# A 512-step recurrence on one core: the Wx products of the last block made in two parts of eight steps

## The chip, the cores and the metric

The kernel runs on one core of one Trainium2 chip; the other cores are idle. A core has TensorE (PE in the profile: matmuls; its weight loads are listed as PEld), VectorE (DVE), ScalarE (ACT), GpSimd (POOL) and SyncE (SP, which here only starts DMAs). The engines run their own instruction streams in order and meet at semaphores. The metric is the device time of one execution in microseconds (us), as the median of several.

## The reference, cut to what matters

```python
# B = 32 sequences, SEQ = 512 steps, D = H = 512
def L0(x, y, w0):                       # y is cond
    ys = y / sqrt(512)
    d = rsqrt(einsum('bi,io->bo', ys * ys, w0 * w0) + 1e-8)
    return einsum('bsi,io->bso', x * ys[:, None, :], w0) * d[:, None, :]

def L1(x, h0, Wx, Wh, b):               # h0 is cond
    xw = einsum('ntd,dh->nth', x, Wx) + b
    step = lambda h, xw_t: tanh(xw_t + h @ Wh)      # 512 steps, one after the other
    return all_h

x1  = x + L0(x, cond, w0)
out = x1 + L1(x1, cond, Wx, Wh, b)
```

Two big products (x with w0, x1 with Wx) can be made for many steps at once. The product h @ Wh cannot: each of its 512 steps needs the tanh of the step before.

## The kernel before, in words

Time is cut into 32 blocks of 16 steps (`NB`, `STEPS`). A tile holds 128 partitions of the features and, along the free dimension, 16 steps x 32 sequences = 512 columns; the 512 features are four such chunks (`c` for the output, `k` for the input). Block n's steps run in `window(n)`, and every engine has its own `window(n)`, written out by hand as a loop over the step t. There is no scheduler: the order in the file is the order on each engine. In the rest of the text the blocks are counted from 0, so the last is block 31 and the one ahead of it is block 30; "step 7" is t = 7 of the block at hand.

**One step.** TensorE makes the chain of 16 float32 matmuls (`chain`, L766: h_t as weights, Wh streaming, 128 columns each, four column groups of 32 side by side) into a PSUM bank z, on top of x @ Wx, which VectorE has put there (`seed`, L533). ScalarE takes the tanh in two halves (`tanh`, L292), VectorE transposes the two halves into h_t (L548), and the next chain may start. That loop is serial.

**Beside the steps.** While the loop runs, TensorE fills its time with passes (`tile`, L690). A pass is four matmuls, one for each column group, 128x512 in float16. Each product is made in three passes per (c, k), as high x low, high x high and low x high halves of the operands, so a chunk of 512 features takes 12 passes. `fill(n)` lists the passes of window n in order: y chunks 1 to 3 of block n+1 (36 passes, products with w0, bank `y_ps`), the Wx products of block n+1 (48 passes, bank `xw_ps`), and y chunk 0 of block n+2 (12 passes). `window` makes a chain and then up to `PASSES = 6` of them per step: 96 passes in 16 steps. In block 30 there is no block n+2 and the list ends after 84 passes, 14 steps. In block 31 the list is empty. Where a step has fewer than `WARM = 3` passes, `keep_warm` adds passes into a bank that nobody reads, up to three, except in step 15.

**What the other engines do for block n+1 in window n.** VectorE scales y chunk c out of PSUM (`scale_y`, L512) in steps 0, 2, 4 and 6, placed in its stream after that step's transposes and ahead of the next step's seed. GpSimd adds x to it (`sum_x1`, L362), which gives x1. ScalarE rounds x1 to its high half and scales it (`x1_high`, L306 and L308, two instructions) in steps 1, 3, 5 and 7, right after that step's tanh and ahead of the next. GpSimd takes the low half (`x1_low`, L366). GpSimd's order in a window is: last quarter of the output sum of the block before, then for each c `sum_x1` and `x1_low`, with the first quarter of the block's own output sum (`sum_out`, L383) after c = 1. Out of the Wx banks, ScalarE adds the bias (`add_bias`, L319) in steps 10 to 13 and VectorE transposes into xwb (`turn_xwb`, L517) in steps 11 to 14; the first seed of block n+1 waits for all four. In window 30 every one of these instructions still runs for block 31, while the ones for blocks n+2 and n+3 are gone. xwb holds two blocks, and the Wx products have three banks.

The names that the prediction uses are `window`, `fill`, `xw_chunks`, `y_chunk` and `keep_warm` on TensorE, `scale_y`, `seed`, `turn_xwb` on VectorE, `add_bias`, `x1_high`, `tanh` on ScalarE.

Of the kernel before, what the change touches and what calls it, by code (L numbers as in the profile page):

```python
# [13 lines left out]
G = 32  # L14
NJ = 4
NC = 4
STEPS = 16
QT = 4
NQ = STEPS // QT
PARTS = 2  # L20
PC = NC // PARTS
# [21 lines left out]
def build(nc, x, cond, w0, wx, wh, bias, out):  # L43
# [13 lines left out]
    with ExitStack() as ctx:  # L57
# [132 lines left out]
        def live(m):  # L190
            return 0 <= m < NB
# [15 lines left out]
        def maxed(m):  # L207

            return m if m <= 2 else 2 + STEPS * (m - 2)

        block = ctx.enter_context(nc.Block())

# [57 lines left out]
        def _(act):  # L270
# [39 lines left out]
            def add_bias(m, c):  # L310
                act.wait_ge(xw_done, NC * m + c + 1)
                after(act, xwb_turned, NC * m + c - 1)
                if m == 0:
                    nc.scalar.activation(xwb_t[:, c % 2], xw_ps[c % 3][:, :], ACT.Identity,  # L314
                                         bias=bias_t[:, c, 0:1]).then_inc(xwb_done, 1)
                    return
                if c == 0:
                    act.wait_ge(xw_down_done, m)
                nc.scalar.activation(xwb_t[:, c % 2], xw_ps[c % 3][:, :], ACT.Identity, bias=bias_t[:, c, 0:1],  # L319
                                     scale=xw_down[:, m % 2:m % 2 + 1]).then_inc(xwb_done, 1)  # L320

            def window(n):
                ahead, nxt = n + 2, n + 1
                for t in range(STEPS):
                    tanh(n, t)
                    if n == 0 and t in (0, 2, 4, 6):
                        split_w(1, wx_sb, wx_hi, t // 2, wx_hi_done, 0)
                    if live(nxt) and t in (1, 3, 5, 7):
                        x1_high(nxt, t // 2)
                    if live(ahead) and t in (10, 11, 12, 13):  # L330
                        xs_high(ahead, t - 10)
                    if live(nxt) and t in (10, 11, 12, 13):
                        add_bias(nxt, t - 10)

            act.wait_ge(w0_in, NJ * DMA)
# [90 lines left out]
        def _(dve):  # L426
# [88 lines left out]
            def turn_xwb(m, c):  # L515
                dve.wait_ge(xwb_done, NC * m + c + 1)
                nc.vector.transpose(xwb[:, m % 2, :, G * c:G * c + G],  # L517
                                    xwb_t[:, c % 2].rearrange("p (t b) -> p t b", b=B)).then_inc(xwb_turned, 1)

# [6 lines left out]
            def seed(n, t):  # L526
                if t == 0:
                    dve.wait_ge(xwb_turned, NC * n + NC)
                if STEPS * n + t < 2:
                    dve.wait_ge(z_marked, 2)  # L530
                else:
                    dve.wait_ge(h_done, PARTS * (STEPS * n + t - 1))
                nc.vector.tensor_copy(z[t % 2][:, 0:128], xwb[:, n % 2, t]).then_inc(z_seeded, 1)  # L533

            def window(n):
                far, ahead, nxt = n + 3, n + 2, n + 1
                for t in range(STEPS):
# [20 lines left out]
                    if live(nxt) and t in (11, 12, 13, 14):  # L558
                        turn_xwb(nxt, t - 11)
                    if live(ahead):  # L560
                        if t == 0:
# [124 lines left out]
        def _(pe):  # L686
# [6 lines left out]
            def y_chunk(m, c):  # L693
# [5 lines left out]
                for k in range(NC):  # L699
# [9 lines left out]
                    tile(ps, w0_lo, xs_hi[:, k], c, k, k == 0, False)  # L709
                    yield  # L710
                    tile(ps, w0_hi, xs_hi[:, k], c, k, False, False)
                    yield
                    if c == 0:
                        pe.wait_ge(xs_lo_done, NC * (m - 1) + k + 1)
                    mm = tile(ps, w0_hi, xs_lo[:, k], c, k, False, k == NC - 1)
                    if k < NC - 1:
                        yield
                mm.then_inc(y_done, 1)
                if m > 0:
                    yield  # L720

# [3 lines left out]

            def xw_chunks(m):
                for c, k in XW_PARTS:
                    ps = xw_ps[c % 3]
                    if k == 0:
# [13 lines left out]
                    if c == 0:  # L743
                        pe.wait_ge(x1_hi_done, NC * (m - 1) + k + 1)
                        if m == 1:
                            pe.wait_ge(wx_lo_done, k + 1)
                    tile(ps, wx_lo, x1_hi[:, k], c, k, k == 0, False)
                    yield
                    tile(ps, wx_hi, x1_hi[:, k], c, k, False, False)
                    yield  # L750
                    if c == 0:
                        pe.wait_ge(x1_lo_done, NC * (m - 1) + k + 1)
                    mm = tile(ps, wx_hi, x1_lo[:, k], c, k, False, k == NC - 1)
                    if k == NC - 1:
                        mm.then_inc(xw_done, 1)
                    yield

# [21 lines left out]

            PASSES = 6  # L780
            WARM = 3

# [4 lines left out]
            def fill(n):  # L787
# [5 lines left out]
                if live(ahead):  # L793
                    yield from y_chunk(ahead, 0)

            def window(n):
                products = fill(n)
                for t in range(STEPS):
                    chain(n, t)
                    if t == 2 and live(n + 2):  # L800
                        top_sum(n + 2)
                    filled = 0
                    while filled < PASSES and next(products, True) is None:
                        filled += 1
                    if filled < WARM and t < STEPS - 1:
                        keep_warm(WARM - filled)
                for _ in products:
# [57 lines left out]
```

## Time and profile before

| | |
|---|---|
| time, median of 3 executions | 1173.82 us (1173.81 to 1174.43) |
| the profiled execution's own time | 1174.22 us |
| its span, first to last instruction | 1172.2 us |
| mean granted TensorE clock | 0.996 |
| PE busy | 1141.8 us, 97% |
| DVE / ACT / POOL busy | 728.3 (62%) / 504.1 (43%) / 769.4 (66%) us |
| first chain of block 30, of block 31, last chain | 1103.28, 1137.20, 1164.28 us |

The time is that of the device, the span is what the profile covers; 2.0 us of the profiled execution lie outside the span. A timeline row gives the start, the duration in us, the engine, the line and operation, out<-in, and how many instructions are merged in it; in brackets the idle time of the engine before it and the engine that ended it. Matmuls overlap, so the duration of a row (0.43 for a pass) is longer than the distance to the next one (0.22), and it is the distance that adds up.

### The profile page before, as it was taken

The page shows a single profiled execution, that of the slowest core. Times are in us where ns is not written, and L with a number is a line of the kernel's source. Part 1 is how long each engine was busy: PE and PEld are TensorE (multiplying, and loading weights), DVE is VectorE, ACT ScalarE, POOL GpSimd, SP SyncE. Part 2 cuts the span into 40 slices and gives each one's busy share as a digit, 9 for nine tenths or more (in the row PEclk, how much of TensorE's full clock was granted, in tenths as well). Part 3 has the DMA queues.
Part 4 walks back from the last instruction along what each step waited for, and adds up shares of the span by engine and source line. Part 5 has one row for each costly group of instructions (what it writes and reads, how often), then busy time and mean ns, then how long its engine had stood idle before and what let it go on. Part 6 is the DMA issues. An engine that isn't in the chain of part 4 may idle for free.

```text
span 1172.2 us, 65584 instructions
## 1 busy us (share of the span) xinstructions
PE 1141.8 (97%) x28912; PEld 898.5 (77%) x28912; DVE 728.3 (62%) x2827; ACT 504.1 (43%) x1549; POOL 769.4 (66%) x636
## 2 busy tenths in 40 slices
PE   5889999999999999999999999999999999999997
PEld 1268888888888888888888888888888888888875
DVE  5556666666666666666666666666666666665543
ACT  1354444443444444444444444444444445444431
POOL 0576767766676776677776676777667777667631
PEclk9899999999999999999999999999999999999999
DMA  9412222222222222222222222222222222211111
GB/s 191 72 32 56 73 68 64 60 68 52 70 66 66 59 73 54 62 69 68 58 70 61 59 71 66 66 57 71 57 62 67 69 59 71 57 33 37 40 39 48
DMA packets 148900, 74.58 MB, mean 64 GB/s; under 512 B 15876, under 2 KB 147080, under 8 KB 148616
## 3 DMA queue, kind: packets, MB, share of 16 engines
q1 hardware_dynamic: 148040, 69.34, 24.8%
q8 instruction: 228, 3.74, 1.4%
q10 hardware_dynamic: 576, 1.05, 0.4%
q14 instruction: 56, 0.46, 0.1%
HBM read 36.77 MB, written 33.55 MB: 60 GB/s over the span
## 4 chain that ended last, share of the span: by engine, by line
PE 92%; DVE 2%; POOL 2%; ACT 1%; issue 1%; DMA 1%; SPq 1%; POOLq 0%; DVEq 0%
PE z L766 37%; PE xw_ps L690 28%; PE y_ps L690 27%; DMA bias_r<-in_L_cond_b_dram 1%; POOL xs L373 0%; SPq L248 0%; POOL x_t L362 0%; DVE h_t L548 0%; POOL wx_lo L356 0%; DVE xmax L445 0%; ACT h_r L292 0%; ACT x_hi L306 0%; POOL o_t L383 0%; ACT x_s L308 0%; POOL xs_lo L378 0%
## 5 line engine op out<-in xcount | busy, mean ns | idle before, releaser
L766 PE MATMUL z<-wh_sb,h_t 128*32 128x128 f32 x16384 | 555.0, 273 | 5.4 <-DVE h_t L548 4.2
L766 PEld LDWEIGHTS z<-wh_sb,h_t 128*32 128x32 f32 x16384 | 493.9, 110 | 78.7 <-issue 14.0
L548 DVE STREAM_TRANSPOSE h_t<-h_r 128x64 f32<-128x64 f32 x1024 | 190.1, 224 | 413.3 <-ACT h_r L292 413.3
L292 ACT ACTIVATE h_r<-z 128x64 f32<-128x64 f32 x1024 | 172.8, 220 | 558.3 <-PE z L766 554.6
L366 POOL TENSOR_TENSOR x_lo<-x_s,x_hi 128x512 f16<-128x512 f32 x124 | 144.4, 1164 | 179.4 <-ACT x_s L308 179.4
L383 POOL TENSOR_TENSOR o_t<-h_t,x_t 128x512 f32<-128x512 f32 x128 | 164.0, 1281 | 109.2 <-DVE h_t L548 89.8
L690 PE MATMUL y_ps<-xs_hi,w_hi 128*32 128x512 f16 x2176 | 224.9, 379 | 0.0
L690 PE MATMUL xw_ps<-x_hi,wx_hi 128*32 128x512 f16 x1984 | 211.6, 379 | 0.0
L690 PE MATMUL xw_ps<-x_lo,wx_hi 128*32 128x512 f16 x1984 | 211.6, 379 | 0.0
L690 PE MATMUL xw_ps<-x_hi,wx_lo 128*32 128x512 f16 x1984 | 211.6, 379 | 0.0
L690 PE MATMUL y_ps<-xs_lo,w_hi 128*32 128x512 f16 x1984 | 211.2, 379 | 0.0
L690 PE MATMUL y_ps<-xs_hi,w_lo 128*32 128x512 f16 x1984 | 211.2, 379 | 0.0
L362 POOL TENSOR_TENSOR x_t<-yd,x_t 128x512 f32<-128x512 f32 x124 | 158.6, 1279 | 57.4 <-DVE yd L512 57.4
L373 POOL TENSOR_TENSOR xs<-x_t,ys_s 128x512 f32<-128x512 f32 x124 | 158.4, 1288 | 6.7 <-DVE ys_s L494 1.8
L378 POOL TENSOR_TENSOR xs_lo<-xs,xs_hi 128x512 f16<-128x512 f32 x124 | 143.2, 1166 | 2.2 <-ACT xs_hi L298 0.2
L533 DVE COPY z<-xwb 128x128 f32<-128x128 f32 x512 | 141.2, 276 | 1.1
L439 DVE TENSOR_REDUCE xmax<-x_in 128x1 f32<-128x128 f32 x464 | 125.0, 269 | 0.0
L306 ACT ACTIVATE x_hi<-x_t,x_up 128x512 f16<-128x512 f32 x124 | 89.6, 722 | 49.1 <-POOL x_t L362 46.9
L319 ACT ACTIVATE xwb_t<-xw_ps,bias_t,xw_down 128x512 f32<-128x512 f32 x124 | 96.7, 780 | 14.0 <-PE xw_ps L690 14.0
L690 PEld LDWEIGHTS xw_ps<-x_lo,wx_hi 128*32 128x32 f16 x1984 | 71.8, 97 | 35.3
L690 PEld LDWEIGHTS y_ps<-xs_lo,w_hi 128*32 128x32 f16 x1984 | 71.3, 97 | 35.8
L517 DVE STREAM_TRANSPOSE xwb<-xwb_t 128x512 f32<-128x512 f32 x128 | 85.7, 670 | 11.1 <-ACT xwb_t L314 11.1
(80 smaller groups left out, 873.4 us busy)
## 6 DMA issues: line engine op xcount, KB each, us to landing
out_dram<-o_r SPq DMA_DIRECT2D x512, 64.0 KB, 1.8
x_in<-in_x_dram SPq DMA_DIRECT2D x448, 64.0 KB, 2.3
x_in<-in_x_dram SPq DMA_DIRECT2D x16, 256.0 KB, 10.1
w_sb<-in_L_cond_weight_dram ACTq DMA_DIRECT2D x4, 256.0 KB, 4.7
wx_sb<-in_L_cond_Wx_dram SPq DMA_DIRECT2D x4, 256.0 KB, 9.0
wh_sb<-in_L_cond_Wh_dram SPq DMA_DIRECT2D x4, 256.0 KB, 9.2
cond_r<-in_cond_dram SPq DMA_DIRECT2D x4, 16.0 KB, 3.9
bias_r<-in_L_cond_b_dram SPq DMA_DIRECT2D x1, 2.0 KB
```

Source lines behind the costliest of these rows:

```text
L292: nc.scalar.activation(h_r[:, t % 2, at:at + PW], z[t % 2][:, at:at + PW], ACT.Tanh).then_inc(h_done, 1)
L319: nc.scalar.activation(xwb_t[:, c % 2], xw_ps[c % 3][:, :], ACT.Identity, bias=bias_t[:, c, 0:1], scale=xw_down[:, m % 2:m % 2 + 1]).then_ ...
L362: nc.gpsimd.tensor_tensor(x1_t[:, m % 2, c], yd[:, c % 2], x_t[:, m % 2, c], ALU.add).then_inc(x1_done, 1)
L366: nc.gpsimd.tensor_tensor(x1_lo[:, c], x1_s[:, c % 2], x1_hi[:, c], ALU.subtract).then_inc(x1_lo_done, 1)
L373: nc.gpsimd.tensor_tensor(xs[:, c % 2], x_t[:, m % 2, c], ys_s[:, c:c + 1, :].broadcast_to([128, STEPS, B]), ALU.mult).then_inc(xs_scaled, 1)
L378: nc.gpsimd.tensor_tensor(xs_lo[:, c], cols(xs[:, c % 2]), xs_hi[:, c], ALU.subtract).then_inc(xs_lo_done, 1)
L383: nc.gpsimd.tensor_tensor(o_t[:, q % 2].rearrange("p (t c b) -> p c t b", t=QT, c=NC), h_t[:, QT * q:QT * q + QT].rearrange("p t c b -> p ...
L439: nc.vector.tensor_reduce(xmax[:, t:t + 1], x_in[:, m % NX, t, :], AXIS.X, ALU.max, apply_absolute_value=True).then_inc(x_maxed, 1)
L533: nc.vector.tensor_copy(z[t % 2][:, 0:128], xwb[:, n % 2, t]).then_inc(z_seeded, 1)
L548: nc.vector.transpose(h_t[:, t, PC * part:PC * part + PC].rearrange("p c b -> p (c b)"), h_r[:, t % 2, PW * part:PW * part + PW]).then_inc ...
L690: mm = nc.tensor.matmul(ps[G * j:G * j + G, :], w[:, k, at:at + G], a, start=first, stop=last)
L766: mm = nc.tensor.matmul(z[t % 2][G * j:G * j + G, 0:128], h_t[:, (t - 1) % STEPS, k], wh_sb[:, k, 128 * j:128 * j + 128], start=False, sto ...
```

## The change

The Wx products of the last block are made in two parts. To the code, the second part is a block of number 32 (`NB`): `steps_of`, `cols_of` and `x_block` map block 31 to steps 0 to 7 and "block 32" to steps 8 to 15 of block 31's x1 and xwb. A pass of either part has 256 columns instead of 512. The first part stays in the list of window 30, the second is the whole list of window 31. A pass of 512 columns now counts 2, one of 256 counts 1, and a step's limit is 12 in most windows, 10 in window 30 (five full passes) and 8 in window 31 (eight half passes). `add_bias` and `turn_xwb` handle 256 columns for block 31; those of the second part are added to window 31 in steps 4 (two of them), 5 and 6, and the seed of step 8 of block 31 waits for them. The limit below which `keep_warm` steps in is unchanged in effect.

```diff
+HALF = STEPS // 2
+        def steps_of(m):
+            return slice(0, STEPS) if m < NB - 1 else slice(HALF * (m - NB + 1), HALF * (m - NB + 2))
+        def cols_of(m):
+            return slice(B * steps_of(m).start, B * steps_of(m).stop)
+        def x_block(m):
+            return min(m, NB - 1)
...
@@ ScalarE, add_bias and window
+                size, held = cols_of(m).stop - cols_of(m).start, x_block(m)
                 if c == 0:
-                    act.wait_ge(xw_down_done, m)
-                nc.scalar.activation(xwb_t[:, c % 2], xw_ps[c % 3][:, :], ACT.Identity, bias=bias_t[:, c, 0:1],
-                                     scale=xw_down[:, m % 2:m % 2 + 1]).then_inc(xwb_done, 1)
+                    act.wait_ge(xw_down_done, held)
+                nc.scalar.activation(xwb_t[:, c % 2, 0:size], xw_ps[c % 3][:, 0:size], ACT.Identity, bias=bias_t[:, c, 0:1],
+                                     scale=xw_down[:, held % 2:held % 2 + 1]).then_inc(xwb_done, 1)
...
+                    if n == NB - 1 and t in (4, 5, 6):
+                        if t == 4:
+                            add_bias(NB, 0)
+                        add_bias(NB, t - 3)
@@ VectorE, turn_xwb, seed and window
+                size = cols_of(m).stop - cols_of(m).start
-                nc.vector.transpose(xwb[:, m % 2, :, G * c:G * c + G],
-                                    xwb_t[:, c % 2].rearrange("p (t b) -> p t b", b=B)).then_inc(xwb_turned, 1)
+                nc.vector.transpose(xwb[:, x_block(m) % 2, steps_of(m), G * c:G * c + G],
+                                    xwb_t[:, c % 2, 0:size].rearrange("p (t b) -> p t b", b=B)).then_inc(xwb_turned, 1)
...
+                if n == NB - 1 and t == HALF:
+                    dve.wait_ge(xwb_turned, NC * NB + NC)
...
+                    if n == NB - 1 and t in (4, 5, 6):
+                        if t == 4:
+                            turn_xwb(NB, 0)
+                        turn_xwb(NB, t - 3)
@@ TensorE, y_chunk, xw_chunks, fill and window (in y_chunk every yield becomes yield 2)
             def xw_chunks(m):
+                cost = 2 if m < NB - 1 else 1
...
-                    ps = xw_ps[c % 3]
+                    ps = xw_ps[c % 3][:, 0:cols_of(m).stop - cols_of(m).start]
...
-                    tile(ps, wx_lo, x1_hi[:, k], c, k, k == 0, False)
-                    yield
+                    tile(ps, wx_lo, x1_hi[:, k, cols_of(m)], c, k, k == 0, False)
+                    yield cost
...
-            PASSES = 6
-            WARM = 3
+            FULL, WARM = 12, 3
+            LATE = {NB - 2: 10, NB - 1: 8}
...
+                if n == NB - 1:
+                    yield from xw_chunks(NB)
...
-                    filled = 0
-                    while filled < PASSES and next(products, True) is None:
-                        filled += 1
-                    if filled < WARM and t < STEPS - 1:
-                        keep_warm(WARM - filled)
+                    filled, cost = 0, 1
+                    while cost and filled < LATE.get(n, FULL):
+                        cost = next(products, 0)
+                        filled += cost
+                    if filled < 2 * WARM and t < STEPS - 1:
+                        keep_warm(WARM - filled // 2)
```

What this does to the instruction streams is shown at three places. The first is TensorE in block 30, from the chain of step 5 of the kernel before (z1) into step 6 (z0); y_ps1 is y chunk 3 of block 31, and its last pass, xs_lo by w0_hi, is what `scale_y` of step 6 waits for.

```order
L766 MATMUL z1<-wh_sb,h_t 32x128 x16
L690 MATMUL y_ps1<-xs_hi,w0_lo 32x512 x4
L690 MATMUL y_ps1<-xs_hi,w0_hi 32x512 x4
L690 MATMUL y_ps1<-xs_lo,w0_hi 32x512 x4
L690 MATMUL y_ps1<-xs_hi,w0_lo 32x512 x4
L690 MATMUL y_ps1<-xs_hi,w0_hi 32x512 x4
L690 MATMUL y_ps1<-xs_lo,w0_hi 32x512 x4
L766 MATMUL z0<-wh_sb,h_t 32x128 x16
L690 MATMUL xw_ps0<-x1_hi,wx_lo 32x512 x4
L690 MATMUL xw_ps0<-x1_hi,wx_hi 32x512 x4
L690 MATMUL xw_ps0<-x1_lo,wx_hi 32x512 x4
```

After the change the same stretch of passes lies behind the chains of step 6 (z0) and step 7 (z1):

```order
L791 MATMUL z0<-wh_sb,h_t 32x128 x16
L714 MATMUL y_ps1<-xs_hi,w0_lo 32x512 x4
L714 MATMUL y_ps1<-xs_hi,w0_hi 32x512 x4
L714 MATMUL y_ps1<-xs_lo,w0_hi 32x512 x4
L714 MATMUL y_ps1<-xs_hi,w0_lo 32x512 x4
L714 MATMUL y_ps1<-xs_hi,w0_hi 32x512 x4
L791 MATMUL z1<-wh_sb,h_t 32x128 x16
L714 MATMUL y_ps1<-xs_lo,w0_hi 32x512 x4
L714 MATMUL xw_ps0<-x1_hi,wx_lo 32x256 x4
L714 MATMUL xw_ps0<-x1_hi,wx_hi 32x256 x4
L714 MATMUL xw_ps0<-x1_lo,wx_hi 32x256 x4
```

The last pass of y chunk 3, which stood behind the chain of step 5, now stands behind the chain of step 7, and the Wx passes behind it have half the columns.

The second place is TensorE at the border of blocks 30 and 31, before (the chains of step 15 and of step 0, then passes that only keep the engine busy):

```order
L766 MATMUL z1<-wh_sb,h_t 32x128 x16
L766 MATMUL z0<-wh_sb,h_t 32x128 x16
L690 MATMUL y_ps0<-xs_hi,w0_hi 32x512 x12
L766 MATMUL z1<-wh_sb,h_t 32x128 x16
L690 MATMUL y_ps0<-xs_hi,w0_hi 32x512 x12
```

and after, from the same two chains:

```order
L791 MATMUL z1<-wh_sb,h_t 32x128 x16
L791 MATMUL z0<-wh_sb,h_t 32x128 x16
L714 MATMUL xw_ps0<-x1_hi,wx_lo 32x256 x4
L714 MATMUL xw_ps0<-x1_hi,wx_hi 32x256 x4
L714 MATMUL xw_ps0<-x1_lo,wx_hi 32x256 x4
L714 MATMUL xw_ps0<-x1_hi,wx_lo 32x256 x4
```

Three idle passes of 512 columns have become eight passes of 256 columns that do work, in each of steps 0 to 5 of block 31.

The third place is VectorE in block 31, before, from the transposes of step 4:

```order
L548 STREAM_TRANSPOSE h_t<-h_r 128x64 [waits h_done,o_summed]
L548 STREAM_TRANSPOSE h_t<-h_r 128x64 [waits h_done]
L533 COPY z0<-xwb 128x128 [waits h_done]
L548 STREAM_TRANSPOSE h_t<-h_r 128x64 [waits h_done] x2
L533 COPY z1<-xwb 128x128 [waits h_done]
L548 STREAM_TRANSPOSE h_t<-h_r 128x64 [waits h_done] x2
L533 COPY z0<-xwb 128x128 [waits h_done]
```

and after:

```order
L568 STREAM_TRANSPOSE h_t<-h_r 128x64 [waits h_done,o_summed]
L568 STREAM_TRANSPOSE h_t<-h_r 128x64 [waits h_done]
L535 STREAM_TRANSPOSE xwb<-xwb_t 128x8x32 [waits xwb_done] x2
L553 COPY z0<-xwb 128x128 [waits h_done]
L568 STREAM_TRANSPOSE h_t<-h_r 128x64 [waits h_done] x2
L535 STREAM_TRANSPOSE xwb<-xwb_t 128x8x32 [waits xwb_done]
L553 COPY z1<-xwb 128x128 [waits h_done]
L568 STREAM_TRANSPOSE h_t<-h_r 128x64 [waits h_done] x2
L535 STREAM_TRANSPOSE xwb<-xwb_t 128x8x32 [waits xwb_done]
L553 COPY z0<-xwb 128x128 [waits h_done,xwb_turned]
```

Four transposes of half size have come between the steps' transposes and the seeds, and the seed of step 8 has one more semaphore to wait for.

## Rows read from the trace of the kernel before

**Rows 1.** The page, busy time with its share of the span.
```profile
PE 1141.8 (97%) x28912; PEld 898.5 (77%) x28912; DVE 728.3 (62%) x2827; ACT 504.1 (43%) x1549; POOL 769.4 (66%) x636
```
**Rows 2.** The chain that ended last, block 30, step 7: start, us, what.
```profile
1117.37 1.30 PE xw_ps L690 x24
1118.67 0.87 PE z L766 x32
```
**Rows 3.** Timeline, PE alone, chains of block 30 and the start of block 31.
```profile
1103.28 1.08 PE L766 MATMUL z<-wh_sb,h_t 128*32 128x128 f32 x32
...
1131.47 1.08 PE L766 MATMUL z<-wh_sb,h_t 128*32 128x128 f32 x32
...
1133.42 0.43 PE L690 MATMUL xw_ps<-x_lo,wx_hi 128*32 128x512 f16 x4
1133.64 1.08 PE L766 MATMUL z<-wh_sb,h_t 128*32 128x128 f32 x32
...
1137.20 1.08 PE L766 MATMUL z<-wh_sb,h_t 128*32 128x128 f32 x32 [0.70 <-DVE h_t L548]
...
1139.06 1.08 PE L766 MATMUL z<-wh_sb,h_t 128*32 128x128 f32 x32
```
**Rows 4.** Timeline, all engines, one step of block 31.
```profile
1140.85 1.08 PE L766 MATMUL z<-wh_sb,h_t 128*32 128x128 f32 x32
...
1141.72 0.86 PE L690 MATMUL y_ps<-xs_hi,w_hi 128*32 128x512 f16 x12
1141.99 0.34 ACT L292 ACTIVATE h_r<-z 128x64 f32<-128x64 f32 x2 [1.45 <-PE z L766]
1142.24 0.37 DVE L548 STREAM_TRANSPOSE h_t<-h_r 128x64 f32<-128x64 f32 x2 [1.22 <-ACT h_r L292]
...
1142.63 1.08 PE L766 MATMUL z<-wh_sb,h_t 128*32 128x128 f32 x32
```
**Rows 5.** Timeline, POOL alone, block 30, steps 3 to 5.
```profile
1110.04 1.28 POOL L362 TENSOR_TENSOR x_t<-yd,x_t 128x512 f32<-128x512 f32 x1 [0.38 <-DVE yd L512]
1112.76 1.16 POOL L366 TENSOR_TENSOR x_lo<-x_s,x_hi 128x512 f16<-128x512 f32 x1 [1.45 <-ACT x_s L308]
...
1115.12 1.28 POOL L362 TENSOR_TENSOR x_t<-yd,x_t 128x512 f32<-128x512 f32 x1
```
**Rows 6.** Timeline, ACT alone, block 30, steps 5, 6 and 13.
```profile
1116.43 0.72 ACT L306 ACTIVATE x_hi<-x_t,x_up 128x512 f16<-128x512 f32 x1 [0.84 <-POOL x_t L362]
1117.07 0.70 ACT L308 ACTIVATE x_s<-x_t,x_up 128x512 f32<-128x512 f32 x1
1117.68 0.32 ACT L292 ACTIVATE h_r<-z 128x64 f32<-128x64 f32 x2
...
1133.89 0.78 ACT L319 ACTIVATE xwb_t<-xw_ps,bias_t,xw_down 128x512 f32<-128x512 f32 x1 [0.94 <-PE xw_ps L690]
```
**Rows 7.** Timeline, DVE alone, block 30, steps 2, 6 and 14.
```profile
1109.30 0.65 DVE L512 TENSOR_TENSOR yd<-y_ps,dem_b 128x512 f32<-128x512 f32 x1
1109.88 0.28 DVE L533 COPY z<-xwb 128x128 f32<-128x128 f32 x1
...
1117.91 0.37 DVE L548 STREAM_TRANSPOSE h_t<-h_r 128x64 f32<-128x64 f32 x2 [1.83 <-ACT h_r L292]
...
1135.32 0.67 DVE L517 STREAM_TRANSPOSE xwb<-xwb_t 128x512 f32<-128x512 f32 x1
```
**Rows 8.** Timeline, PEld alone, weight loads of one pass in block 30.
```profile
1130.39 0.14 PEld L690 LDWEIGHTS xw_ps<-x_lo,wx_hi 128*32 128x32 f16 x4
```
**Rows 9.** Timeline, PE alone, before the first window, after a long idle time.
```profile
48.61 6.40 PE L690 MATMUL xw_ps<-x_t,wx_sb 128*32 128x512 f32 x32 [3.31 <-ACT xwb_t L314]
```
**Rows 10.** Stretches: busy PE, PEld, DVE, ACT, POOL, granted clock, DMA share, GB/s.
```profile
48.00:54.00 6.00, 5.39 (x28) 1.39 (x32) 2.02 (x3) 1.82 (x3) 1.55 (x2) 0.50 0.00 0
1136.00:1153.00 17.00, 15.69 (x416) 10.96 (x406) 5.94 (x29) 3.28 (x20) 2.56 (x2) 1.00 0.08 20
```

More of the change, by code:

```diff
@@ L709, in y_chunk @@
                     tile(ps, w0_lo, xs_hi[:, k], c, k, k == 0, False)
-                    yield
+                    yield 2
                     tile(ps, w0_hi, xs_hi[:, k], c, k, False, False)
-                    yield
+                    yield 2
                     if c == 0:
@@ L716, in y_chunk @@
                     if k < NC - 1:
-                        yield
+                        yield 2
                 mm.then_inc(y_done, 1)
                 if m > 0:
-                    yield
+                    yield 2
             XW_PARTS = [(0, 0), (0, 1), (1, 0), (1, 1), (0, 2), (1, 2), (2, 0), (2, 1), (0, 3), (1, 3), (2, 2), (2, 3),
@@ L743, in xw_chunks @@
                     if c == 0:
-                        pe.wait_ge(x1_hi_done, NC * (m - 1) + k + 1)
+                        pe.wait_ge(x1_hi_done, NC * (x_block(m) - 1) + k + 1)
                         if m == 1:
                             pe.wait_ge(wx_lo_done, k + 1)
-                    tile(ps, wx_lo, x1_hi[:, k], c, k, k == 0, False)
-                    yield
-                    tile(ps, wx_hi, x1_hi[:, k], c, k, False, False)
-                    yield
+                    tile(ps, wx_lo, x1_hi[:, k, cols_of(m)], c, k, k == 0, False)
+                    yield cost
+                    tile(ps, wx_hi, x1_hi[:, k, cols_of(m)], c, k, False, False)
+                    yield cost
                     if c == 0:
-                        pe.wait_ge(x1_lo_done, NC * (m - 1) + k + 1)
-                    mm = tile(ps, wx_hi, x1_lo[:, k], c, k, False, k == NC - 1)
+                        pe.wait_ge(x1_lo_done, NC * (x_block(m) - 1) + k + 1)
+                    mm = tile(ps, wx_hi, x1_lo[:, k, cols_of(m)], c, k, False, k == NC - 1)
                     if k == NC - 1:
                         mm.then_inc(xw_done, 1)
-                    yield
+                    yield cost
             def chain(n, t):
```

## The prediction

> **What bounds the kernel now.** I read the busy shares first: PE stands at 97% and no other engine above 77% [rows 1], so TensorE is the suspect. The chain of waits then says how: a regular step is 0.87 us of chain and 1.30 us of six passes, one after the other, 2.17 in all [rows 2]. In these steps a pass costs 1.30 / 6 = 0.217 us and nothing else counts. Third, the timeline of blocks 30 and 31, since the change touches nothing before the first chain of block 30 at 1103.28. Block 30 takes 1137.20 - 1103.28 = 33.92 us [rows 3]: fourteen steps of 2.168 (the chain at 1131.47 to the one at 1133.64 is the last but one of them), then two short ones, 3.56 together. The short steps show the second limit. Chain start, 1.14 to the tanh, 0.25 to the transposes, 0.39 to the next chain: 1.78 us, in which TensorE is done with its three passes early and waits [rows 4]. Where VectorE has another semaphore to look at, in steps 0, 4, 8 and 12, it is 1.86 (1137.20 to 1139.06) [rows 3]. So a step lasts as long as the longer of two things: 0.87 + 0.217 per pass, or 1.79 to 1.86. That leaves 2.168 - 1.79 = 0.38 us to win in a full step, and at 5 passes TensorE (0.87 + 1.08 = 1.95) is still the longer one.
>
> **What the change saves on TensorE.** Block 30 loses 24 full passes' worth of Wx work, 60 remain: twelve steps of five, then four short ones. For a pass of 256 columns the trace has no row. From below it is half of 0.217, 0.108; from above, 0.217, if it cost as much as a full one. The nearest row is the chain: 32 matmul records in eight groups of four, each group with its four weight loads, in 0.87 us, 0.109 per group [rows 2]. I take 0.109. Steps 0 to 6 then last 1.95, steps 7 to 11 (one full and eight half passes, or ten half passes) 1.96: 13.65 + 9.80 = 23.45. Steps 12 to 15 are short: 1.86 + 3 x 1.79 = 7.23. Block 30 would take 30.68, which is 3.24 us less.
>
> Block 31 gets eight half passes in each of steps 0 to 5: 0.87 + 8 x 0.109 = 1.74, just under 1.79. The passes replace idle ones, and the cover is thin, 0.05 us; I cost them at nothing. Its new ScalarE work: a bias row of 512 columns takes 0.78 [rows 6] and half a tanh, 64 columns, about 0.22 (two of them 0.34, overlapping) [rows 4], so 256 columns take about 0.46, bounds 0.22 and 0.78. A transpose likewise: 0.67 at 512 columns [rows 7], about 0.22 at 64 (two in 0.37), so 0.41, bounds 0.22 and 0.67. Step 4 has two of each. From the chain's start: tanh to 1.48, bias rows to 2.3, VectorE's transposes to 2.7, seed to 2.95. The next transposes are due at 1.86 + 1.39 = 3.25, so this hides. At the upper bounds they would be 0.5 us late, once. Steps 5 and 6 have one of each and hide at either bound. The seed of step 8 stands behind them in VectorE's stream and finds its semaphore there. No DMA is moved past anything; SyncE's waits are as before.
>
> **What the change costs beside TensorE.** The x1 work for block 31 in window 30 has its own pace, and it doesn't get shorter with the passes. It goes scale_y on VectorE, sum_x1 on GpSimd, x1_high on ScalarE, x1_low on GpSimd, and each c waits for the c before. Already before, it runs into the steps once: ScalarE waits 0.84 us for sum_x1 of c = 2, and the tanh of step 6 starts right behind x1_high, at 1117.68 [rows 6]. By the steps it was due at 1103.28 + 6 x 2.168 + 1.14 = 1117.43, so it is 0.25 late, and the 0.38 us by which TensorE is slower than the loop covered that. After the change three such delays stand uncovered. I count from 1103.28.
>
> (1) From sum_x1 of c = 1 at 1110.04 to sum_x1 of c = 2 at 1115.12 the work passes between GpSimd and ScalarE without slack: sum_x1, x1_high (for which GpSimd waits 1.45), x1_low, the output sum, sum_x1. Ahead of it GpSimd sat idle for 0.38, until scale_y [rows 5]. A quicker TensorE can pull all this forward by those 0.38 at most, since GpSimd isn't free earlier. So the transposes of step 6, at 1117.91 before [rows 7], come at 14.63 - 0.38 = 14.25, and the chain of step 7, 0.39 later, at 14.64. TensorE alone would have had it at 7 x 1.95 = 13.65. Loss 0.99.
>
> (2) With five passes a step, the 36th and last y pass falls into step 7 instead of step 5, while scale_y of c = 3 stays in VectorE's stream in step 6. In it the seed of step 8 and the transposes of step 7 are queued behind scale_y, and the chain of step 8 waits for both. From the chain of step 7: 0.87 to the pass, 0.47 from the start of a last pass to the engine that waits for it (1133.42 to 1133.89 [rows 3, 6]; that is ScalarE, I take it for VectorE too), 0.58 from scale_y to the seed (1109.30 to 1109.88 [rows 7]), 0.21 for a seed of 0.28 that overlaps the next by 0.07 as those two do, and 0.39: 2.52. TensorE needs 1.96. Loss 0.56.
>
> (3) The same late scale_y starts sum_x1 0.74 later (1109.30 to 1110.04), x1_high 1.31 after that, the tanh behind it 1.25 later, the transposes 0.23, the chain 0.39 [rows 4 to 7]: 3.92 after scale_y, or 1.34 + 3.92 = 5.26 after the chain of step 7, for the chain of step 9. By (2) and a plain step it would have been 2.52 + 1.96 = 4.48. Loss 0.78.
>
> So the chain of step 9 stands at 14.64 + 5.26 = 19.90, where it was at 9 x 2.168 = 19.51: up to there the change is behind. Three steps of 1.96 and 7.23 of short ones bring block 31's first chain to 33.01, against 33.92. Sum: 3.24 - 0.99 - 0.56 - 0.78 = 0.91 us won. The span becomes 1172.2 - 0.9 = 1171.3, that execution 1174.22 - 0.9 = 1173.3; it lay 0.4 over the median, so I take the gain from the median: 1173.82 - 0.91 = 1172.9.
>
> Uncertain in it: the 0.38 of (1), between 0 and 0.38; the 0.47 of (2) on VectorE, some 0.1 either way, which counts in (2) and (3) through one start, so once; block 31's step 4, 0 to 0.5. Together the gain lies between 0 and 1.2, the time between 1172.6 and 1173.9 with the runs' own scatter.
>
> **A rule against the half pass.** Four weight loads of a pass take 0.14 us [rows 8], inside a pass of 0.217. The Trainium skill, TensorE: Matmul & The Clock Gate, Part 3, The mechanism, says that a weight load runs beside a matmul in flight only where the row groups differ, and here every load uses all rows. By it a half pass would pay loads and columns in turn, 0.14 + 0.108 = 0.25, and the change would end at about 1185. The trace disagrees: a full pass has loads and columns in the time of its columns, and so do the chain's groups of 0.109.
>
> **The rivals.** *No stall.* If the x1 work keeps out of the way, the gain is the whole 3.24 us, 1170.6. For it: in 31 windows of before it cost nothing. Against it: the 0.84 and the tanh behind x1_high [rows 6]; in (2) and (3) the order in VectorE's stream leaves no way round.
>
> *The half pass costs more than half.* This is the slower side. It works where TensorE sets the step: in block 31 from 1.79 = 0.87 + 8 h, which is h = 0.115 us a half pass, and in steps 9 to 11. Each 0.01 more costs 6 x 0.08 + 3 x 0.10 = 0.78 us. From h = 0.109 the first 0.006 are free in block 31 (0.18 us for the others), so the 0.91 are gone at about h = 0.125 and the 0.2% at 0.155. At h = 0.217 the price is 6 x 0.81 + 3 x 1.08 + 0.3 each in steps 7 and 8 = 8.7, time 1181.6. For it: no such pass is in the trace. Against it: the groups of 0.109.
>
> *The clock drops.* TensorE idles 0.99, 0.56 and 0.78 us within three steps. After 3.31 us of idle time [rows 9] the granted clock was 0.50 over six us, which is 1.2 of 2.4 GHz; with the 0.70 at 1137.20 [rows 3] and a wait in each step it stayed at 1.00 [rows 10]. Between those ends the new waits are near the second. Six us at half clock would cost some 3 us, time 1175.9.
>
> **How the numbers follow.** The runs of before lie within 0.6 us, so I take 0.2%, 2.35 us, as what can be told from no change. Forecast 74%, no stall 14%, dearer half pass 8%, clock 4%. Of the forecast's 74, 2 are faster and 1 slower by more than that; of the no-stall case 13 of 14 are faster; of the half pass 5 of 8 are slower, of the clock 2 of 4; the rest is within it. Faster 15%, same 77%, slower 8%. The range: the no-stall case at 1170.6 is in, above it reaches to 1174.6, which holds the half pass up to about 0.135; the rest, near one in ten, lies outside.
>
> **What would show it.** Right: in block 30 the chains are 1.95 apart up to step 6; the chain of step 7 comes about a microsecond late, with the tanh of step 6 directly behind x1_high; scale_y of c = 3 starts after the chain of step 7, not before; the chain of step 9 stands near 19.9 and block 31's first at 33.0 after block 30's first; passes of 256 columns are 0.109 apart; steps of block 31 stay at 1.79 and 1.86. Wrong: no gaps on PE in steps 6 to 8 and block 30 at 30.7 (no stall); steps of 1.9 or more at the start of block 31 (half pass); a granted clock under 1.00 after 1115 (clock).

## The result and the profile after

The changed kernel is slower: 1175.79 us (median of 11 executions) against 1172.49 (11 of the kernel before), ratio 1.0025, 95% interval 1.0015 to 1.0036. The prediction was 1172.9, in a range up to 1174.6, no difference that can be told. It was wrong.

Executions of one kernel scatter by some 4 us (1170.97 to 1174.70 before, 1173.24 to 1177.44 after), and the profiled execution of the changed kernel has a span of 1172.1 us, no longer than the 1172.2 of before. In the traces much of that scatter lies ahead of block 30: its first chain stands at 1101.14 here and at 1103.28 before, and between 1100.88 and 1103.31 in the other traces of this study. So I compare block times: from first chain to first chain for block 30, from first to last chain for block 31. Each is of one trace. In the kernel before and the runs made from it block 30 repeats to 0.02 us. Block 31 of the changed kernel does not: three kernels with the same instructions there (this one and the two on the losses in block 30, below) took 29.81, 30.08 and 30.37 us.

| kernel | block 30 | block 31 | together |
|---|---|---|---|
| before | 33.92 | 27.08 | 61.00 |
| predicted | 33.01 | 27.08 | 60.09 |
| after | 33.28 | 29.81 | 63.09 |

The two blocks are 2.09 us longer; the ratio's interval is 1.8 to 4.2 us, so they account for the loss within it. Block 30 gained nearly what was predicted. Block 31, where nothing was to happen, lost 2.73.

These are the chains of the changed kernel, in the timeline of PE alone; they answer to [rows 3].

```profile
1101.14 1.08 PE L791 MATMUL z<-wh_sb,h_t 128*32 128x128 f32 x32
...
1112.86 1.08 PE L791 MATMUL z<-wh_sb,h_t 128*32 128x128 f32 x32
1115.73 1.08 PE L791 MATMUL z<-wh_sb,h_t 128*32 128x128 f32 x32 [0.71 <-DVE h_t L568]
1118.25 1.08 PE L791 MATMUL z<-wh_sb,h_t 128*32 128x128 f32 x32 [0.35 <-DVE h_t L568]
1121.08 1.08 PE L791 MATMUL z<-wh_sb,h_t 128*32 128x128 f32 x32 [0.66 <-DVE h_t L568]
1123.04 1.08 PE L791 MATMUL z<-wh_sb,h_t 128*32 128x128 f32 x32
1125.26 1.05 PE L791 MATMUL z<-wh_sb,h_t 128*32 128x128 f32 x32
...
1134.42 1.08 PE L791 MATMUL z<-wh_sb,h_t 128*32 128x128 f32 x32 [0.70 <-DVE h_t L568]
1136.28 1.07 PE L791 MATMUL z<-wh_sb,h_t 128*32 128x128 f32 x31
1137.65 0.30 PE L791 MATMUL z<-wh_sb,h_t 128*32 128x128 f32 x1 [0.30 <-issue]
1138.63 1.08 PE L791 MATMUL z<-wh_sb,h_t 128*32 128x128 f32 x32
1140.42 1.07 PE L791 MATMUL z<-wh_sb,h_t 128*32 128x128 f32 x30
1142.24 0.30 PE L791 MATMUL z<-wh_sb,h_t 128*32 128x128 f32 x1 [0.75 <-issue]
...
1143.33 1.08 PE L791 MATMUL z<-wh_sb,h_t 128*32 128x128 f32 x32
...
1145.32 0.29 PE L714 MATMUL xw_ps<-x_hi,wx_lo 128*32 128x256 f16 x4 [0.47 <-ACT xwb_t L332]
...
1147.84 1.08 PE L791 MATMUL z<-wh_sb,h_t 128*32 128x128 f32 x32
```

In block 30 the chains of steps 7, 8 and 9 come late, released by VectorE, as predicted. In block 31 two chains break off after 31 and 30 of their 32 matmul records, and what released TensorE is "issue": it waited for nothing that the profile shows. Step 1 takes 2.35 us in place of 1.79, step 3 takes 2.91. The row at 1145.32 is a third thing, a wait for ScalarE in the middle of step 4's passes. By steps the loss is 0.56, 1.12, 0.57, 0.29 and 0.18 us in steps 1, 3, 4, 5 and 8.

The same lateness in block 30 from ScalarE's and VectorE's side, first ACT alone (it answers to [rows 6]), then DVE alone ([rows 7]):

```profile
1113.87 0.72 ACT L318 ACTIVATE x_hi<-x_t,x_up 128x512 f16<-128x512 f32 x1 [1.49 <-POOL x_t L379]
...
1115.11 0.31 ACT L304 ACTIVATE h_r<-z 128x64 f32<-128x64 f32 x2
...
1119.15 0.72 ACT L318 ACTIVATE x_hi<-x_t,x_up 128x512 f16<-128x512 f32 x1 [1.94 <-POOL x_t L379]
...
1120.39 0.31 ACT L304 ACTIVATE h_r<-z 128x64 f32<-128x64 f32 x2
```

```profile
1115.34 0.37 DVE L568 STREAM_TRANSPOSE h_t<-h_r 128x64 f32<-128x64 f32 x2 [2.48 <-ACT h_r L304]
1117.07 0.69 DVE L529 TENSOR_TENSOR yd<-y_ps,dem_b 128x512 f32<-128x512 f32 x1 [1.36 <-PE y_ps L714]
1117.68 0.28 DVE L553 COPY z<-xwb 128x128 f32<-128x128 f32 x1
1117.87 0.36 DVE L568 STREAM_TRANSPOSE h_t<-h_r 128x64 f32<-128x64 f32 x2
```

Both tanhs stand directly behind x1_high, which waited for GpSimd; scale_y waits 1.36 us for the pass that has moved to step 7, and seed and transposes follow it without a gap.

What "issue" is can be counted in the trace. Count the starts of TensorE's instructions, weight loads, matmuls and the 617 waits for semaphores together: the gaps in steps 1, 3 and 5 (0.57, 1.02 and 0.21 us from start to start; a row's bracket leaves out the matmul still running) stand at the 57281st, 57537th and 57793rd, which are 256 apart. The page has a DMA queue whose packets fit: 229 packets, 3.75 MB, 16.4 KB each, while PE and PEld have 2 x 29,056 instructions, 254 for each packet, and 256 with the waits.

```profile
PE 1138.0 (97%) x29056; PEld 900.1 (77%) x29056; DVE 729.3 (62%) x2831; ACT 504.6 (43%) x1553; POOL 769.5 (66%) x636
...
q8 instruction: 229, 3.75, 1.4%
```

So TensorE's instructions arrive in pages of 256. When the instructions at those three counts started, 223, 224 and 225 packets had landed, here and in the kernel before: one more for each page. Read packet by packet in the trace, the ones ahead of the three gaps ran from 1135.38, 1139.54 and 1144.22 for 0.9 to 1.2 us, and the instructions that had been missing started at 1137.65, 1142.24 and 1146.74, 1.3 to 1.6 us after their packet ended. In block 31 of before a page lasts 5.2 us (88 instructions in a step of 1.8), its packet ends 2.3 us or more ahead of its first instruction, and TensorE never waits for one. Eight half passes make it 128 in a step, which is a page in 3.6 us.

The clock took no part: in this stretch view of block 31 of the changed kernel (columns as in [rows 10]) it is 1.00.

```profile
1134.42:1164.23 29.81, 27.65 (x780) 21.19 (x781) 12.68 (x53) 6.90 (x34) 5.13 (x4) 1.00 0.16 40
```

### The profile page after: what moved, and what is told of

It reads as the page before. It is cut to its first block, busy times and chain, and to the rows that moved or that the text cites. A ratio compares the mean times of both kernels' runs of the same rounds, so it can differ in the third digit from the quotient of the medians.

```text
span 1172.1 us, 65886 instructions
## 1 busy us (share of the span) xinstructions
PE 1138.0 (97%) x29056; PEld 900.1 (77%) x29056; DVE 729.3 (62%) x2831; ACT 504.6 (43%) x1553; POOL 769.5 (66%) x636
## 3 DMA queue, kind: packets, MB, share of 16 engines
q8 instruction: 229, 3.75, 1.4%
## 4 chain that ended last, share of the span: by engine, by line
PE 90%; DVE 3%; POOL 3%; ACT 2%; issue 1%; DMA 1%; SPq 0%; POOLq 0%; DVEq 0%; ACTq 0%
PE z L791 37%; PE xw_ps L714 27%; PE y_ps L714 26%; DMA x_in<-in_x_dram 1%; POOL x_t L379 1%; POOL xs L390 0%; ACT x_hi L318 0%; POOL wx_lo L373 0%; DVE xmax L462 0%; DVE x_t L448 0%; ACT x_s L320 0%; DVE h_t L568 0%; POOL o_t L400 0%; ACT h_r L304 0%; POOL x_lo L383 0%
## 5 line engine op out<-in xcount | busy, mean ns | idle before, releaser
L714 PE MATMUL y_ps<-xs_hi,w_hi 128*32 128x512 f16 x2128 | 221.7, 379 | 0.0
L714 PE MATMUL xw_ps<-x_hi,wx_lo 128*32 128x512 f16 (+1 forms) x2048 | 215.3, 372 | 0.5 <-ACT xwb_t L332 0.5
L714 PE MATMUL xw_ps<-x_hi,wx_hi 128*32 128x512 f16 (+1 forms) x2048 | 215.3, 372 | 0.0
L714 PE MATMUL xw_ps<-x_lo,wx_hi 128*32 128x512 f16 (+1 forms) x2048 | 215.3, 372 | 0.0
L332 ACT ACTIVATE xwb_t<-xw_ps,bias_t,xw_down 128x512 f32<-128x512 f32 (+1 forms) x128 | 98.0, 767 | 12.7 <-PE xw_ps L714 12.7
L714 PEld LDWEIGHTS xw_ps<-x_lo,wx_hi 128*32 128x32 f16 x2048 | 74.5, 97 | 34.2
L535 DVE STREAM_TRANSPOSE xwb<-xwb_t 128x512 f32<-128x512 f32 (+1 forms) x132 | 86.5, 656 | 8.9 <-ACT xwb_t L326 8.4
```

The costliest lines, as they stand in the source:

```text
L332: nc.scalar.activation(xwb_t[:, c % 2, 0:size], xw_ps[c % 3][:, 0:size], ACT.Identity, bias=bias_t[:, c, 0:1], scale=xw_down[:, held % 2:h ...
L714: mm = nc.tensor.matmul(ps[G * j:G * j + G, :], w[:, k, at:at + G], a, start=first, stop=last)
```

## The experiments

Theory A is the pages: block 31 is long since TensorE waits for its instructions. B says that data and bank waits make it long, C that passes of 256 columns are dearer in the array. D came later: a page takes a fixed time, 4.55 us.

**Idle passes in block 31 of the kernel before.** No data, no new waits; only the number and width of the idle passes differ. The edit for six passes of 256 columns; the other two have 32 for 256, or 8 for 6:

```diff
+            def keep_warm_last():
+                for _ in range(6):
+                    tile(y_ps[0][:, 0:256], w0_hi, xs_hi[:, 0, 0:256], 0, 0, True, True)
...
-                    if filled < WARM and t < STEPS - 1:
+                    if n == NB - 1 and t < STEPS - 1:
+                        keep_warm_last()
+                    elif filled < WARM and t < STEPS - 1:
                         keep_warm(WARM - filled)
```

> The kernel before, with one thing changed: in block 31 the idle passes of each step are six of 256 columns in place of three of 512. The columns that TensorE streams stay the same, its instructions per step go from 88 to 112 (a chain counts 64, a pass 8). Measured is first chain to last chain of block 31, 27.08 us before. Theory A (TensorE's instructions arrive in pages of 256, and a page takes about 4.55 us, the distance between the stalls at 1137.65, 1142.24 and 1146.74 in the changed kernel): 112 per step is 2.29 steps a page, 4.13 us at 1.805, less than 4.55, so a step becomes 1.99 once the lead is used up: 29 to 30 us, with stalls inside the chains 256 instructions apart. Theory B (the stalls of the changed kernel are waits for its data and banks): no such wait is here, 27.1. Theory C (passes of 256 columns are dearer in the array): only if a pass takes over 0.15 us, 0.87 + 6 x 0.15 = 1.79, would anything show; else 27.1.

> The kernel before, with six idle passes of 32 columns in each step of block 31 in place of three of 512: 112 instructions per step again, but an eighth of the columns. Theory A (instruction pages): the same 29 to 30 us from the first chain to the last of block 31 as with 256 columns. Theories B and C (data waits, array time): 27.1 us, since there is less work and no wait. TensorE is busy for little more than half of a step, so the granted clock has to be looked at.

> The kernel before, with eight idle passes of 256 columns in each step of block 31: the stream of the changed kernel's steps 0 to 5 (128 instructions a step), through 15 steps, without its data, its ScalarE and VectorE work and its waits. Theory A: 128 per step at 4.55 us a page is 2.275 us a step, 15 steps 34.1 us, less up to 1 us of lead: 33 to 34 us. Theory B: 0.87 + 8 x 0.109 = 1.74 is under 1.79, so 27.1 us. Theory C: at most what the array adds, 0.1 us a step, 28.5 us.

Measured for block 31: 27.83, 27.31 and 29.56 us; block 30 33.92 to 33.93 in all three, clock 1.00 in the steps. With eight passes there is a gap of 0.15 to 0.70 us at every 256th instruction, the same counts as in the changed kernel (57281, 57537 and on to 58817), and the loss is 2.48 us with no data to wait for, though over fifteen steps, where the changed kernel loses 2.7 with six. The first gap, PE alone:

```profile
1138.03 1.08 PE L766 MATMUL z<-wh_sb,h_t 128*32 128x128 f32 x32
1138.90 0.86 PE L690 MATMUL y_ps<-xs_hi,w_hi 128*32 128x256 f16 x23
1139.97 0.49 PE L690 MATMUL y_ps<-xs_hi,w_hi 128*32 128x256 f16 x9 [0.22 <-issue]
```

That rules out B as the cause of these gaps. Six passes of 32 columns lose 0.23 us though they carry an eighth of the columns, which C cannot do; 0.17 of it is a gap at the 57281st instruction. But A was wrong in size: 29 to 30 expected with six passes, 33 to 34 with eight. The pages with eight passes lasted 3.6 to 4.2 us, not 4.55. Why six passes lost 0.5 us more with 256 columns than with 32, at the same count of instructions, stays open.

**The bank wait alone.** The fourth chunk's twelve passes (c = 3) use the bank of c = 0 and wait for its bias row, which ScalarE makes in step 10 of block 30 and step 4 of block 31. The prediction overlooked it.

```diff
@@ ScalarE, add_bias
-                nc.scalar.activation(xwb_t[:, c % 2, 0:size], xw_ps[c % 3][:, 0:size], ACT.Identity, bias=bias_t[:, c, 0:1],
+                ps = y_ps[1] if m >= NB - 1 and c == 3 else xw_ps[c % 3]
+                nc.scalar.activation(xwb_t[:, c % 2, 0:size], ps[:, 0:size], ACT.Identity, bias=bias_t[:, c, 0:1],
...
@@ TensorE, xw_chunks
-                    ps = xw_ps[c % 3][:, 0:cols_of(m).stop - cols_of(m).start]
+                    own = m >= NB - 1 and c == 3
+                    ps = (y_ps[1] if own else xw_ps[c % 3])[:, 0:cols_of(m).stop - cols_of(m).start]
                     if k == 0:
-                        after(pe, xwb_done, NC * m + XW_FREE[c])
+                        if own:
+                            pe.wait_ge(yd_done, NC * NB)
+                            after(pe, xwb_done, NC * m)
+                        else:
+                            after(pe, xwb_done, NC * m + XW_FREE[c])
```

> The changed kernel, with the fourth chunk of the last block's two Wx parts in a bank that is free then (y_ps1), so that TensorE no longer waits for ScalarE's bias row of the first chunk, in step 10 of block 30 (0.26 us late in the changed kernel) and in step 4 of block 31 (2.43 us in place of 1.86). Theory A (pages): block 30 shrinks by 0.26 to 33.0 us; block 31 stays near 29.8, at 29.3 to 29.8, since three pages at 4.55 us set steps 0 to 5 and the wait only stood inside that time. Theory B (bank waits): block 31 falls by the whole 0.6 and the stalls at 1137.65 and 1142.24, which have another cause then, are left open: 29.2 or less.

Step 10 of block 30 falls from 2.22 to 1.96 us, but other steps, 12 above all, lose 0.17 of it again (33.19 for the block). Block 31 takes 30.15 us, no less than 29.81: the wait goes, the page stalls (gaps of 0.84, 1.02 and 0.73 us in steps 1, 3 and 5) fill its place. Steps 4 and 5 together take 4.49 us, and 4.51 with the wait. The wait in step 4 cost nothing by itself here.

**The place of the page borders.** Idle passes of 32 columns ahead of the first block shift every later instruction in its page and change nothing else in blocks 30 and 31. The edit with seven passes, 56 instructions; nine passes are 72:

```diff
+            pe.wait_ge(yd_done, NC)
+            for _ in range(7):
+                tile(y_ps[1][:, 0:32], w0_hi, xs_hi[:, 0, 0:32], 0, 0, True, True)
             for n in range(NB):
                 window(n)
```

> The changed kernel with 56 more instructions on TensorE before the first block: seven idle passes of 32 columns where it waits anyway. Nothing in blocks 30 and 31 changes but the place of the page borders, which come 56 instructions earlier in the program: from just behind the chains of steps 1, 3 and 5 of block 31 (instruction 193 from block 31's first chain) to just inside them (137). Theory A (instructions arrive in pages of 256; the next page's fetch starts about 0.95 us after the first chain that is let go behind a page's start, takes 1.1, and can be used 1.4 later, 3.5 us in all): the next chain is let go a whole step after the border, 1.75 + 3.5 = 5.2 us a page where two steps need 3.6; no or little stall at step 1, about 1.6 at steps 3 and 5: block 31 at 30 to 31 us. Theory D (a page takes a fixed 4.55 us, the old form of A): 29.8 as before the shift. Theory B (data and bank waits): 29.8, since no wait has changed.

> The changed kernel with 72 more instructions on TensorE before the first block, 16 more than the run beside it: the page borders fall 7 instructions ahead of the chains of steps 1, 3 and 5 of block 31. Theory A: the next chain is let go about 0.2 us after the border, 3.7 us a page against 3.6 needed: stalls of 0 to 0.2 each, and the bank wait of step 4 (0.6) stays: block 31 at 27.6 to 28.3 us. Theory D (fixed 4.55 us a page): 29.8. Theory B (data and bank waits): 29.8.

> The kernel before with the 72 idle instructions ahead of the first block: a control of the shift itself. By theory A there are no page stalls to move, since 88 instructions a step in block 31 take 5.2 us a page: block 30 33.92 and block 31 27.1 us, as without. If the idle passes themselves help or hurt, it would show here.

Block 31 takes 28.21 us with 56 instructions and 28.48 with 72, block 30 33.31 and 33.30; the control is 33.92 and 27.08, as without. A shift that moves no work takes 1.3 to 1.6 of the 2.7 us away, more than the 0.6 by which block 31 differs among the kernels without it, and neither D nor B allows that. The chains of the 56 shift, PE alone: step 1 is nearly whole again (1.90 us) and step 2 whole, and the steps that are left long are 3 (2.24, with a gap of 0.35 at its page border) and 4 (2.43, the bank, which now counts).

```profile
1134.19 1.08 PE L791 MATMUL z<-wh_sb,h_t 128*32 128x128 f32 x32 [0.71 <-DVE h_t L568]
1136.05 1.09 PE L791 MATMUL z<-wh_sb,h_t 128*32 128x128 f32 x30
...
1137.95 1.08 PE L791 MATMUL z<-wh_sb,h_t 128*32 128x128 f32 x32
1139.74 1.43 PE L791 MATMUL z<-wh_sb,h_t 128*32 128x128 f32 x29
...
1141.98 1.08 PE L791 MATMUL z<-wh_sb,h_t 128*32 128x128 f32 x32
1144.41 1.05 PE L791 MATMUL z<-wh_sb,h_t 128*32 128x128 f32 x32
```

The detail of A fell with it: I had the 56 shift at 30 to 31. The next page's packet did not wait for the next chain there; it started 1.06 us after the page's first instruction. In the changed kernel, with the border at the end of a chain, it started 1.9 to 2.05 us after. The 72 shift came out above its 27.6 to 28.3 too, with a gap of 0.60 us at the border in step 2. The place of the border matters; what triggers a fetch is not shown.

**The losses in block 30, one by one.**

```diff
-                    while cost and filled < LATE.get(n, FULL):
+                    while cost and filled < (FULL if (n, t) == (NB - 2, 0) else LATE.get(n, FULL)):
@@ the other kernel: GpSimd's window
-                    if c == 1:
+                    if c == (3 if n == NB - 2 else 1):
                         sum_out(n, 0)
```

> The changed kernel with six passes instead of five in step 0 of block 30, and nothing else: the 36th y pass then lies in step 6, where scale_y of c = 3 stands, not in step 7. If losses (2) and (3) of the prediction are that pass: the chain of step 7 still comes at 14.6 after block 30's first (loss (1) is the x1 work's), but the chains of steps 8 and 9 follow at 1.96 each, 18.5 in place of 19.94, and block 30 takes 31.8 us, not 33.28. If the late chains of steps 8 and 9 have another cause, block 30 takes 0.2 us more than now, 33.5.

> The changed kernel with GpSimd's first quarter of the output sum in block 30 behind the x1 work of all four chunks, not between the second and the third. If loss (1) is GpSimd's queue: sum_x1 of c = 2 starts some 0.9 us earlier (then scale_y sets it), the chain of step 7 comes at 13.7 to 13.8 and not at 14.59, (2) and (3) stay at 2.5 and 2.75 a step, and block 30 takes 32.3 us. If the chain of step 7 waits for something else, block 30 stays at 33.3.

With the sixth pass in step 0 the chain of step 7 stands at 14.81 after the block's first (0.22 of it is the pass) and steps 7 and 8 take 1.97 and 1.96: losses (2) and (3) are gone. PE alone:

```profile
1101.58 1.08 PE L791 MATMUL z<-wh_sb,h_t 128*32 128x128 f32 x32
...
1113.51 1.08 PE L791 MATMUL z<-wh_sb,h_t 128*32 128x128 f32 x32
1116.39 1.08 PE L791 MATMUL z<-wh_sb,h_t 128*32 128x128 f32 x32 [0.72 <-DVE h_t L568]
1118.36 1.08 PE L791 MATMUL z<-wh_sb,h_t 128*32 128x128 f32 x32
```

With the output sum later the chain of step 7 stands at 13.74, steps 7 and 8 at 2.52 and 2.84: loss (1) is gone, the others stay. PE alone:

```profile
1101.65 1.08 PE L791 MATMUL z<-wh_sb,h_t 128*32 128x128 f32 x32
...
1115.39 1.08 PE L791 MATMUL z<-wh_sb,h_t 128*32 128x128 f32 x32
1117.91 1.08 PE L791 MATMUL z<-wh_sb,h_t 128*32 128x128 f32 x32 [0.35 <-DVE h_t L568]
```

The blocks came out longer than expected, 32.48 (31.8) and 32.73 (32.3): what was won ahead was partly given back, to the bank wait with the six passes (2.43 us in step 10) and to late steps 12 and 14, which have gaps at page borders.

**Together.** Bank, step 0 and output sum in one kernel, then with the 72 instructions ahead.

> The changed kernel with three edits: the fourth chunk of the two Wx parts in a free bank (as in the run with that alone); six passes in step 0 of block 30, so that y chunk 3 ends in step 6 and not in step 7; and GpSimd's first quarter of the output sum in block 30 behind the x1 work of all four chunks. The prediction's losses (1), (2) and (3) should go: (1) since sum_x1 of c = 2 comes 1.24 us earlier, (2) and (3) since scale_y of c = 3 no longer waits for a pass of the next step. Step 0 costs 0.22. Block 30: 2.17 + 6 x 1.95 + 5 x 1.96 + 0.3 left of (3) + 7.23 = 31.2 us, against 33.28. If the x1 work isn't what held the chains of steps 7 to 9, block 30 stays at 33.0 to 33.5. Block 31 stays between 29 and 30.5, by where its page borders fall.

> The same three edits and the 72 instructions ahead of the first block. Theory A: block 30 at 31.2, block 31 at 27.1 to 27.7 us, together 58.3 to 58.9 against 61.0 before and 63.1 in the changed kernel: 2.1 to 2.7 us under before, a ratio of 0.9977 to 0.9982. Theories B and D for block 31: 29.2 to 29.8, together 60.4 to 61.0, no difference from before. If (1) to (3) are not what cost block 30, it is slower than before.

Block 30 takes 31.48 us (31.2 expected), and 31.09 with the shift; block 31 30.16, and 27.63 with the shift. The second kernel's two blocks take 58.72 us against 61.00 before, and it is faster than both kernels: 1171.22 us (11 executions) against 1172.93 of the kernel before (15), ratio 0.9985, interval 0.9976 to 0.9995. Its chains in block 31, PE alone, with steps of 1.85 and 1.79 again in steps 0 to 3; what is left over the 27.08 of before is in step 4 (1.98) and behind it:

```profile
1133.87 1.08 PE L797 MATMUL z<-wh_sb,h_t 128*32 128x128 f32 x32 [0.71 <-DVE h_t L569]
1135.72 1.08 PE L797 MATMUL z<-wh_sb,h_t 128*32 128x128 f32 x32
1137.51 1.08 PE L797 MATMUL z<-wh_sb,h_t 128*32 128x128 f32 x32
1139.30 1.08 PE L797 MATMUL z<-wh_sb,h_t 128*32 128x128 f32 x32
1141.08 1.08 PE L797 MATMUL z<-wh_sb,h_t 128*32 128x128 f32 x32
1143.06 1.06 PE L797 MATMUL z<-wh_sb,h_t 128*32 128x128 f32 x32
```

## Why the prediction was wrong

*Block 30 was right, for its reasons.* Five passes gave steps of 1.95. The chains of steps 7, 8 and 9 came 14.59, 17.11 and 19.94 us after the block's first; predicted were 14.64, 17.16 and 19.90, and the two experiments took (1) and then (2) with (3) away singly. Half passes follow each other at 0.109 (ten from 1121.95 to 1123.04), as taken. Missed was the bank wait of step 10, 0.26 us, nearly all of what block 30 was off (33.28 for 33.01), though the block got only 0.09 shorter when that wait alone was taken out.

*The step that failed* is "The passes replace idle ones, and the cover is thin, 0.05 us; I cost them at nothing." Block 31 cost 2.73 us. The array time behind it held: in step 0 the eight passes end in time. What was not counted is that passes of half the columns are twice the instructions for the same columns, so that a step has 128 instructions in place of 88, and that TensorE has to be fed with them: a page in 3.6 us in place of 5.2. Eight idle passes a step, with that number of instructions and no work, cost 2.48 us over fifteen steps. The trace of before, though not the rows, held a warning in its packets. In block 31 they ended 2.3 to 3.8 us ahead of the page's first instruction, and in the changed kernel's stalls 1.3 to 1.6, so by my estimate the least slack was 0.7 to 1.0 us a page, less than the 1.6 by which the change quickens one. The label "issue" gave none: it stands at PEld in block 31 of before too, but there each such load starts within 0.01 us of the end of the transposes and so waits for h_t.

The account of step 4 was short by one wait as well. ScalarE's and VectorE's new work there hid, as the prediction has it, but TensorE's own passes wait for the first bias row, 0.57 us; behind the page stalls that cost nothing, and with the 56 or 72 instructions ahead it is the longest loss left.

*The rival nearest to the outcome* was the half pass that costs more than half, in place (steps 0 to 5 of block 31) and in its sign, steps of 1.9 us or more at the start of block 31. Its mechanism is refuted, since the passes are 0.109 apart, and so is the price that hangs on it. *No stall* and *the clock drops* did not happen.

*The rule on weight loads*, which I weighed against [rows 8], stays refuted here by the half passes: four loads and four matmuls of 256 columns every 0.109 us.

*The range* ended at 1174.6. It held only costs of the kinds that I had thought of. Its scatter of 0.6 us came from three executions; eleven spread over 3.7 us, with a median 1.33 us lower. A slip without effect: the chains at 1131.47 and 1133.64 bound the last of the fourteen full steps, not the last but one.

## What to carry to other kernels

Where a change keeps the columns and splits the instructions, count instructions per us on the engine as well as its array time, above all in a stretch that waits for a serial loop. The count alone does not decide: in block 30 of the changed kernel, where TensorE sets the step, steps of ten half passes have 144 instructions in 1.96 us, and the borders in steps 10 and 12 show gaps of only 0.03 and 0.10 us; with the bank edit a page of them took 3.49 us and the next came without a gap. A stall ended by "issue" at a constant number of instructions is the instruction stream, and where its page borders fall can then be worth more than a pass. Before a pace is quickened, follow every engine's queue for the stretch: here one pass that slid from one step to the next held VectorE, and with it two steps.

## What the runs showed of the hardware

TensorE's instructions come in pages of 256, 16.4 KB each, by a queue of their own. The Trainium skill, Runtime: NRT & Kernel Launch, Instruction fetch mechanics, says that instruction memory is refilled in blocks of 256 instructions and that the cost of a crossing is mostly hidden. The trace agrees on the blocks. On the cost it agrees at 112 instructions in 2.17 us and at 88 in 1.8 (no gap of over 0.03 us at a border in the last two blocks of the kernel before), and nearly so at 144 in 1.96. It does not at 128 in 1.8 us, where without a shift gaps of 0.15 to 1.12 us stood at the borders of that stretch, nor quite at 112 in 1.8, where the idle passes had up to 0.71. With the borders moved, 128 in 1.8 had gaps of 0.00 to 0.60.

Where TensorE stalled for a page, its packet took 0.9 to 1.5 us and the first instruction followed 1.2 to 1.8 us after the packet's end. What varied most was the start of the packet after the border ahead of it: 0.3 us in block 30 of the changed kernel (step 10), 1.06 us in block 31 with the 56 shift, 1.9 to 2.05 with the border at the end of a chain. With the border there a page took 4.3 to 4.8 us from its first instruction to the next page's, in the five kernels without a shift; in the run with eight idle passes 3.6 to 4.2.
